# Combine weights of an expert layer from per-partition scalars, with the gate parts one chunk forward in DVE's order

## The chip, the cores and the metric

The kernel runs on one core of one Trainium2 chip. The metric is the device time of one execution in microseconds (us); lower is better. PE is the matmul engine, ACT the scalar engine, DVE the vector engine, POOL the GpSimd engine and SP the engine that only issues DMAs here.

## What is computed

One decoder layer on x of shape (8, 56, 128): causal self-attention with 16 heads and rotary keys and queries, a cross-attention by random features over a context of 1500 tokens, and a feed-forward layer with a shared expert and 8 routed ones. The change lies in the last part:

```python
logits = x_flat @ W_router                        # 8 experts
probs = sigmoid(logits)
topk_probs, topk_idx = top_k(probs, 2)
topk_probs = topk_probs / (sum(topk_probs) + 1e-6)
combine = zeros((N, E)).at[arange(N)[:, None], topk_idx].add(topk_probs)
out = sq_relu(x_flat @ W_sh_up) @ W_sh_down
for e in range(E):
    out = out + combine[:, e:e+1] * (sq_relu(x_flat @ W_up[e]) @ W_down[e])
```

## The kernel before

The 448 tokens lie as 4 pairs of 2 batches; a pair is a tile of 128 partitions (2 x 64 slots, 56 used). In the last stage the hidden width of the 9 experts (shared one first) is cut into 36 chunks of 128, numbered c = 0 to 35, four to an expert. Every product is made of three matmuls on high and low halves, so a chunk takes three matmuls up (L468, L469, L472) and three down.

A chunk goes through the engines so: PE `up(c)` into one of five banks; ACT `relu` (L661); DVE `hidden` (L1016), which squares it into `craw`; ACT `hidden_high` (L668), the high half `hh`; then `hidden_low`, the low half `hl`, on DVE (L794) or, for chunks with c % 8 in 1, 3 and 7, on POOL (L720); PE `down`, whose third matmul (L472) reads the low half. The first three chunks are done earlier for 6 of 8 batches, which is why the code numbers the work of chunk c as `nth(c) = c + 3` and why the operations of chunks 0 to 2 are only 112 columns wide here, those of later chunks 448. Each engine takes its instructions in program order, and the order in each is written out by hand:

- **DVE**, for each c: `hidden` of chunk c, `hidden_low` of chunk c - 1 (unless it is POOL's), one of four gate parts, and at c = 7, 11, ... `expert_out`, which multiplies an expert's sum by its weights `cb` (L1072). The gate parts are `choose_probs` (a memset, 1 + exp and its reciprocal), `choose_top` (the 8 largest of 8 values per pair, and their indices), `choose_share` and `choose_weights`. They run at c = 1, 2, 3 and 4. The last instruction of `choose_weights` (L1113) raises `cmb`.
- **ACT**, for each c: `relu` of chunk c, `hidden_high` of chunk c - 1, at c = 3, 11 and 19 the high half of six chunks of late weights (`weights_high`, L590), and at c = 6 the copy of the turned weights out of PSUM (`cT`, L571).
- **POOL**, for each c: `hidden_low` of chunk c if it is POOL's, `add_expert` (L763), and at c = 3, 11 and 19 the low half of six chunks of weights (`weights_low`, L720, 768 columns).
- **PE**, for each c: `down` of chunk c, `up` of chunk c + 5, and at c = 3 behind them the wait for `cmb` and four transposes of the weights into `X0` (L555).
- **SP** waits for `cT`, stores the weights to DRAM (`share`), and loads each expert's row back, broadcast over 128 partitions (`cb`), which DVE first needs in `expert_out` at c = 11.

`ACT`'s copy of `cT` waits for PE's transposes. `own(name)` is DVE's wait for its own earlier results; DVE needs it wherever one instruction reads what another just wrote.

Of the kernel before, what the change touches and what calls it, by code (L numbers as in the profile page):

```python
# [9 lines left out]
ALU = mybir.AluOpType  # L10
# [14 lines left out]
PAIRS = B // 2  # L25
# [33 lines left out]
def decoder_layer(nc, pack128, wqcat, pack32, ctx_nat, ctx_tr, w_up, w_down, share, out):  # L59
    with ExitStack() as stack:  # L60
        def sb(name, shape, dt=F32):
            return stack.enter_context(nc.sbuf_tensor(name, shape, dt))
# [44 lines left out]
        rfq = sb("rfq", [GR * M, 128])  # L107
        proj4 = sb("proj4", [128, GR, M])
        rf = sb("rf", [128, GL])
        rft = sb("rft", [128, 2, CT, M])  # L110
        kvs = sb("kvs", [GR * M, B, D + 1])
        hh, hl = sb("hh", [128, 4, NT], F32R), sb("hl", [128, 4, NT], F32R)
        den = sb("den", [128, 2])
        x2 = sb("x2", [128, PAIRS, 128])
        y3 = sb("y3", [128, 128])
        y3T = sb("y3T", [128, PAIRS, 128])
        y3h, y3l = sb("y3h", [128, PAIRS, 128], F32R), sb("y3l", [128, PAIRS, 128], F32R)
        gate = sb("gate", [128, 3, PAIRS, E])
        top = sb("top", [128, PAIRS, 8])
        topi = sb("topi", [128, PAIRS, 8], U32)  # L120
        topf = sb("topf", [128, PAIRS, 2])
        tden = sb("tden", [128, 3, PAIRS])
        sel = sb("sel", [128, 5, PAIRS, E])

# [34 lines left out]
        def nth(c):  # L159
            return c + AHEAD  # L160
# [18 lines left out]
        def col(name):  # L179
            a, n = COL[name]  # L180
            return pk[:, a:a + n]
# [10 lines left out]
        s_w = [sem("s_w0"), sem("s_w1")]  # L192
        names = """pads ln_stat ln_mean ln_eps ln_pow y1 yT qc kvtok kvcp kvsq kvss kvms kvpow kvn kvtp kvnT v vv
            pq pk rq rk qadd kadd qtp ktp qT kT sc idm smx sub prb ptp pT pv rsum atn atp atT wo x1 y2 y2tp y2T
            pj rfqp rfq xo den drec x2 y3 y3tp y3T y3l cs rf rft ck kvs wh wl lg en one prbs topv topx topf dsum drc selc cmb
            cmtp cT up rl h hh hlv hlp dn ot acc0 accp ftp fin""".split()
        S = {n: sem("s_" + n) for n in names}

# [369 lines left out]
        def _(act):  # L568
            def copy(dst, src, after, n, done, scale=1.0):
                act.wait_ge(S[after], n)  # L570
                act.activation(dst, src, ACT.Copy, scale=scale).then_inc(S[done], 1)  # L571

            def flat(a):
                return a.rearrange("p a b -> p (a b)")
# [12 lines left out]
            def weights_high(k):  # L587
                act.wait_ge(s_w[k % 2], 16 * (k // 2 + 1))
                j = k % NPC
                act.activation((wuh if k < NPC else wdh)[:, j * PIECE:(j + 1) * PIECE, :], wraw[:, k % 2, :, :],  # L590
                               ACT.Copy).then_inc(S["wh"], 1)
# [64 lines left out]
            def relu(n):  # L656
                c, t = piece(n), span(n)
                act.wait_ge(S["up"], n + 1)
                if n >= 2:
                    act.wait_ge(S["h"], n - 1)  # L660
                act.activation(rl[n % 2][:, t], ubank[c % UB][:, t], ACT.Relu).then_inc(S["rl"], 1)  # L661

            def hidden_high(n):
                c, t = piece(n), span(n)
                act.wait_ge(S["h"], n + 1)
                if c >= 4:
                    act.wait_ge(S["dn"], c - 3)
                act.activation(hh[:, c % 4, t], hf[:, c % 4, t], ACT.Copy).then_inc(S["hh"], 1)  # L668


            p = PAIRS - 1
# [17 lines left out]
            for c in range(1, NCH):  # L689
                relu(nth(c))  # L690
                hidden_high(nth(c - 1))
                if c in LATE_AT:
                    weights_high(2 * NPC - LATE + LATE_AT.index(c))
                if c == 6:
                    copy(flat(cT[:, :, :]), X0[0:E, :], "cmtp", 1, "cT")
            hidden_high(nth(NCH - 1))

# [77 lines left out]
        def _(v):  # L775
            count = {}

            def step(ins, name):

                ins.then_inc(S[name], 1)  # L780
                count[name] = count.get(name, 0) + 1

            def own(name):

                v.wait_ge(S[name], count[name])

            def bcast(a, shape):
                return a.unsqueeze(len(a.shape)).broadcast_to(shape)
# [220 lines left out]
            def hidden(n):  # L1009

                c, t = piece(n), span(n)
                v.wait_ge(S["rl"], n + 1)
                if c >= 4:
                    v.wait_ge(S["hh"], nth(c - 4) + 1)
                    wait_low(v, nth(c - 4))
                step(v.scalar_tensor_tensor(out=hf[:, c % 4, t], in0=ubank[c % UB][:, t], scalar=0.0, in1=rl[n % 2][:, t],  # L1016
                                            op0=ALU.max, op1=ALU.mult), "h")

            def hidden_low(n):
                c, t = piece(n), span(n)  # L1020
                if on_pool(c):
                    return
                v.wait_ge(S["hh"], n + 1)
                if c >= 4:
                    v.wait_ge(S["dn"], c - 3)
                step(low(hl[:, c % 4, t], hf[:, c % 4, t], hh[:, c % 4, t]), "hlv")

            p = PAIRS - 1
# [28 lines left out]
            def expert_out(e):  # L1057

                v.wait_ge(S["dn"], CHUNKS * (e + 1))
                if e == 0:  # L1060
                    step(v.tensor_copy(accv, tok(obank[0][:, 0:NT])), "acc0")
                    return
                v.wait_ge(s_cb[e > 2], 16 * (2 if e <= 2 else E - 2))
                if e == E:
                    for k in range(2):
                        b = slice(k * B // 2, (k + 1) * B // 2)
                        step(v.tensor_tensor(end[:, b, 0:T], tok(obank[e % 2][:, 0:NT])[:, b, :], tok(cb[:, e - 1, :])[:, b, :],
                                             ALU.mult), "ot")
                    return
                if e >= 3:  # L1070
                    v.wait_ge(S["accp"], e - 2)
                step(v.tensor_tensor(ot[:, e % 2, :], obank[e % 2][:, 0:NT], cb[:, e - 1, :], ALU.mult), "ot")  # L1072


            shape = [128, PAIRS, E]
# [16 lines left out]
            def choose_share():  # L1092
                own("topx")
                step(v.tensor_copy(topf[:, :, :], topi[:, :, 0:2]), "topf")
                step(v.tensor_tensor(tden[:, 0, :], top[:, :, 0], top[:, :, 1], ALU.add), "dsum")
                own("dsum")
                step(v.tensor_scalar(tden[:, 1, :], tden[:, 0, :], TOPK_EPS, None, ALU.add), "dsum")
                own("dsum")
                step(v.reciprocal(tden[:, 2, :], tden[:, 1, :]), "drc")
                own("topf")  # L1100
                iota = col("iota").unsqueeze(1).broadcast_to(shape)
                for k in range(2):
                    step(v.tensor_tensor(sel[:, k, :, :], iota, bcast(topf[:, :, k], shape), ALU.is_equal), "selc")

            def choose_weights():
                own("selc")
                for k in range(2):
                    step(v.tensor_tensor(sel[:, 2 + k, :, :], sel[:, k, :, :], bcast(top[:, :, k], shape), ALU.mult), "selc")
                own("selc")
                step(v.tensor_tensor(sel[:, 0, :, :], sel[:, 2, :, :], sel[:, 3, :, :], ALU.add), "selc")  # L1110
                own("selc")
                own("drc")
                step(v.tensor_tensor(sel[:, 4, :, :], sel[:, 0, :, :], bcast(tden[:, 2, :], shape), ALU.mult), "cmb")  # L1113

            for c in range(NCH):
                hidden(nth(c))
                if c == NCH - 1:
                    expert_out(c // CHUNKS - 1)
                if c >= 1:
                    hidden_low(nth(c - 1))  # L1120
                if 1 <= c <= 4:
                    (choose_probs, choose_top, choose_share, choose_weights)[c - 1]()
                if c % CHUNKS == CHUNKS - 1 and CHUNKS < c < NCH - 1:
                    expert_out(c // CHUNKS - 1)
            hidden_low(nth(NCH - 1))
# [60 lines left out]
```

## Time and profile before

| | us |
|---|---|
| time, median of 3 runs | 140.61 (140.28 to 140.88) |
| the profiled execution | 140.75 |
| its span in the trace | 139.0 |
| PE busy | 125.1 (90%) |
| DVE busy | 102.0 (73%) |
| ACT busy | 74.3 (53%) |
| POOL busy | 55.7 (40%) |

Times in the rows are counted from the start of the span. A row of the order of time gives the start, the duration, the engine and line, what is written and read, and in brackets how long the engine sat idle before it and for whom. An instruction's duration includes the time for which it was held after it had started.

### The profile page before, as it was taken

How to read it: one execution, taken by the hardware profiler on the slowest of the kernel's cores; microseconds unless marked ns; L12 is line 12 of the kernel's file. 1: busy time of each engine (PE TensorE's matmuls, PEld its weight loads, DVE VectorE, ACT ScalarE, POOL GpSimd, SP SyncE). 2: the span in 40 equal slices, each digit the busy share in tenths (PEclk: the TensorE clock that was granted, in tenths of full speed). 3: DMA queues.
4: the chain of work that ended last, by engine and by line, in shares of the span. 5: the costliest groups of instructions: out<-in, count | busy, mean ns of one | idle time of the engine just before them, and what ended most of it. 6: DMA issues, size and time to landing. Idle time of an engine off the chain costs nothing.

```text
span 139.0 us, 3148 instructions
## 1 busy us (share of the span) xinstructions
PE 125.1 (90%) x1177; PEld 92.7 (67%) x1177; DVE 102.0 (73%) x253; ACT 74.3 (53%) x160; POOL 55.7 (40%) x54
## 2 busy tenths in 40 slices
PE   4977999999999999999988979969998999999872
PEld 2343687576846866485856858739976887898551
DVE  0616595875767839675683776999799999999972
ACT  3031155627564392718354436658965896786800
POOL 6303005131906065512301141443395769862740
PEclk9999999999999999999999999999999999999999
DMA  4899993489798879850300000000891000000002
GB/s 131 259 311 421 406 424 157 153 276 326 245 322 309 323 230 311 309 183 5 111 3 5 0 0 2 5 0 7 222 349 67 0 2 5 0 2 2 0 0 75
DMA packets 6199, 20.70 MB, mean 149 GB/s; under 512 B 776, under 2 KB 2344, under 8 KB 6184
## 3 DMA queue, kind: packets, MB, share of 16 engines
q1 hardware_dynamic: 6184, 20.50, 42.9%
q8 instruction: 9, 0.15, 0.4%
q14 instruction: 6, 0.05, 0.1%
HBM read 20.22 MB, written 0.28 MB: 148 GB/s over the span
## 4 chain that ended last, share of the span: by engine, by line
PE 52%; DVE 22%; issue 8%; ACT 6%; DMA 6%; SPq 3%; DVEq 0%; POOL 0%; ACTq 0%
DMA craw<-ctx_tr 6%; DVE hl L794 6%; PE RA L416 5%; PE K L275 4%; PE C L263 3%; PE RB L393 3%; DVE craw L1016 3%; PE RB L311 2%; ACT hh L668 2%; ACT pT L571 2%; PE C L472 2%; PE RB L437 2%; PE RA L419 2%; PE K L472 2%; PE RB L315 2%
## 5 line engine op out<-in xcount | busy, mean ns | idle before, releaser
L668 ACT ACTIVATE hh<-craw 128x448 fp32r<-128x448 f32 (+2 forms) x39 | 21.2, 546 | 13.1 <-DVE craw L1016 12.9
L720 POOL TENSOR_TENSOR hl<-craw,hh 128x448 fp32r<-128x448 f32 (+2 forms) x14 | 15.8, 1126 | 23.4 <-ACT hh L668 23.4
L794 DVE TENSOR_TENSOR hl<-craw,hh 128x448 fp32r<-128x448 f32 (+2 forms) x25 | 21.1, 848 | 1.1
L720 POOL TENSOR_TENSOR wul<-wraw,wuh 128x768 fp32r<-128x768 f32 x6 | 10.9, 1816 | 25.2 <-ACT wuh L590 25.2
L720 POOL TENSOR_TENSOR wdl<-wraw,wdh 128x768 fp32r<-128x768 f32 x6 | 11.8, 1958 | 7.4 <-ACT wdh L590 7.4
L709 POOL TENSOR_TENSOR rstd<-vpe,mhalf 128x1 f32<-128x1 f32 (+1 forms) x9 | 5.4, 598 | 15.3 <-DVE vpe L816 15.2
L472 PE MATMUL C<-hl,wdh 128*128 128x448 f32 (+2 forms) x23 | 9.1, 395 | 2.1 <-DVE hl L794 1.3
L571 ACT ACTIVATE qT<-RA 128x1024 f32<-128x1024 f32 x4 | 4.1, 1024 | 12.4 <-PE RA L303 12.4
L1016 DVE SCALAR_TENSOR_TENSOR craw<-RA,rt 128x448 f32<-128x448 f32 (+2 forms) x17 | 9.5, 562 | 1.5 <-ACT rt L661 1.5
L275 PE MATMUL K<-craw,rft 128*32 128x129 f32 x192 | 10.1, 281 | 0.0
L661 ACT ACTIVATE rt<-RA 128x448 f32<-128x448 f32 (+2 forms) x17 | 8.2, 488 | 2.7 <-PE RA L472 2.7
L416 PE MATMUL RA<-kT,qT 64*64 64x56 f32 x256 | 9.1, 221 | 0.0
L763 POOL TENSOR_TENSOR kT<-kT,qT 128x448 f32<-128x448 f32 x7 | 8.8, 1252 | 0.7 <-DVE qT L1072 0.7
L416 PEld LDWEIGHTS RA<-kT,qT 64*64 64x64 f32 x256 | 8.1, 135 | 1.4 <-issue 1.1
L624 ACT ACTIVATE pr<-sm 128x448 f32<-128x448 f32 x8 | 4.6, 578 | 7.3 <-DVE sm L977 7.3
L1016 DVE SCALAR_TENSOR_TENSOR craw<-RB,rt 128x448 f32<-128x448 f32 (+2 forms) x15 | 8.5, 579 | 0.0
L472 PEld LDWEIGHTS C<-hl,wdh 128*128 128x128 f32 x23 | 4.3, 188 | 5.8 <-DVE hl L794 3.2
L263 PE MATMUL C<-craw,pk 128*32 128x384 f32 x64 | 7.0, 497 | 1.2 <-DMA craw<-ctx_tr 1.2
L468 PE MATMUL C<-hh,wdh 128*128 128x448 f32 (+2 forms) x23 | 8.0, 349 | 0.0
L975 DVE TENSOR_REDUCE mx<-RA 128x8 f32<-128x448 f32 x8 | 5.0, 625 | 4.1 <-PE RA L419 3.9
L469 PE MATMUL C<-hh,wdl 128*128 128x448 f32 (+2 forms) x23 | 8.0, 347 | 0.0
L275 PEld LDWEIGHTS K<-craw,rft 128*32 128x32 f32 x192 | 5.8, 109 | 2.8 <-issue 2.5
(166 smaller groups left out, 315.4 us busy)
## 6 DMA issues: line engine op xcount, KB each, us to landing
craw<-ctx_nat SPq DMA_DIRECT2D x8, 780.0 KB, 5.2
craw<-ctx_tr SPq DMA_DIRECT2D x8, 768.0 KB, 6.8
wraw<-w_up SPq DMA_DIRECT2D x6, 384.0 KB, 6.6
wraw<-w_down SPq DMA_DIRECT2D x6, 384.0 KB, 3.5
craw<-share SPq DMA_DIRECT2D x8, 224.0 KB, 4.6
pk<-pack SPq DMA_DIRECT2D x1, 388.0 KB, 5.7
pk<-pack SPq DMA_DIRECT2D x1, 256.0 KB, 2.7
out<-y SPq DMA_DIRECT2D x2, 128.0 KB, 1.7
```

The costliest lines, as they stand in the source:

```text
L263: mm = pe.matmul(C0[M * g:M * (g + 1), 0:GL], col("proj"), ctxtv[:, b % RING, g, :], start=True, stop=True)
L275: mm = pe.matmul(K0[M * g:M * (g + 1), 0:D + 1], rft[:, b % 2, j, :], tiles(b)[:, j, 0:D + 1], start=(j < GR), stop=(j >= CT - GR))
L416: mm = pe.matmul(RA[i * SLOT:(i + 1) * SLOT, o, j * T:(j + 1) * T], qT[r, j, i * SLOT:(i + 1) * SLOT], kT[r, j, i * SLOT:i * SLOT + T], st ...
L468: pe.matmul(bank, wh, xh, start=first, stop=False)
L469: pe.matmul(bank, wl, xh, start=False, stop=False)
L472: return pe.matmul(bank, wh, xl, start=False, stop=last)
L661: act.activation(rl[n % 2][:, t], ubank[c % UB][:, t], ACT.Relu).then_inc(S["rl"], 1)
L668: act.activation(hh[:, c % 4, t], hf[:, c % 4, t], ACT.Copy).then_inc(S["hh"], 1)
L720: pool.tensor_tensor(dst, src, high.bitcast(F32), ALU.subtract).then_inc(S[done], 1)
L763: pool.tensor_tensor(accv, accv, ot[:, e % 2, :].rearrange("p (b t) -> p b t", b=B), ALU.add).then_inc(S["accp"], 1)
L794: return v.tensor_tensor(dst, src, h.bitcast(F32), ALU.subtract)
L1016: step(v.scalar_tensor_tensor(out=hf[:, c % 4, t], in0=ubank[c % UB][:, t], scalar=0.0, in1=rl[n % 2][:, t], op0=ALU.max, op1=ALU.mult), "h")
```

## The change

There are two edits. First, the combine weights: before, two comparisons with the experts' numbers (L1103), two multiplications by the two largest probabilities (L1108), their sum (L1110) and a multiplication by the reciprocal of the denominator (L1113), each over all four pairs at once (32 columns). After, the two probabilities are multiplied by the reciprocal once (`topw`, 8 columns, a wait for the reciprocal in front of it), then one instruction for each of 4 pairs and 2 places compares and multiplies, with the index and the weight as per-partition scalars (8 instructions of 8 columns), and one sum over 32 columns raises `cmb`. Second, the four gate parts run at c = 0, 1, 2 and 3 of DVE's loop where they ran at c = 1 to 4, and ACT's copy of `cT` stands at c = 5 where it stood at c = 6.

```diff
+        topw = sb("topw", [128, PAIRS, 2])
...
-                if c == 6:
+                if c == 5:
                     copy(flat(cT[:, :, :]), X0[0:E, :], "cmtp", 1, "cT")
...
                 step(v.reciprocal(tden[:, 2, :], tden[:, 1, :]), "drc")
+                own("drc")
+                step(v.tensor_tensor(topw[:, :, :], top[:, :, 0:2], bcast(tden[:, 2, :], [128, PAIRS, 2]), ALU.mult), "topw")
+
+            def choose_weights():
                 own("topf")
-                iota = col("iota").unsqueeze(1).broadcast_to(shape)
-                for k in range(2):
-                    step(v.tensor_tensor(sel[:, k, :, :], iota, bcast(topf[:, :, k], shape), ALU.is_equal), "selc")
-
-            def choose_weights():
+                own("topw")
+                for p in range(PAIRS):
+                    for k in range(2):
+                        step(v.tensor_scalar(sel[:, k, p, :], col("iota"), topf[:, p, k:k + 1], topw[:, p, k:k + 1],
+                                             ALU.is_equal, ALU.mult), "selc")
                 own("selc")
-                for k in range(2):
-                    step(v.tensor_tensor(sel[:, 2 + k, :, :], sel[:, k, :, :], bcast(top[:, :, k], shape), ALU.mult), "selc")
-                own("selc")
-                step(v.tensor_tensor(sel[:, 0, :, :], sel[:, 2, :, :], sel[:, 3, :, :], ALU.add), "selc")
-                own("selc")
-                own("drc")
-                step(v.tensor_tensor(sel[:, 4, :, :], sel[:, 0, :, :], bcast(tden[:, 2, :], shape), ALU.mult), "cmb")
+                step(v.tensor_tensor(sel[:, 4, :, :], sel[:, 0, :, :], sel[:, 1, :, :], ALU.add), "cmb")
...
-                if 1 <= c <= 4:
-                    (choose_probs, choose_top, choose_share, choose_weights)[c - 1]()
+                if c <= 3:
+                    (choose_probs, choose_top, choose_share, choose_weights)[c]()
```

## Rows read from the trace of the kernel before

**Rows 1.** The page: the length of the span.
```profile
span 139.0 us, 3148 instructions
```

**Rows 2.** Stretches of the last stage: length, then each engine's busy us, clock, DMA.
```profile
88.00:93.00 5.00, 3.44 (x19) 2.50 (x18) 4.86 (x15) 2.24 (x6) 2.92 (x2) 1.00 0.00 0
93.00:102.50 9.50, 9.44 (x47) 8.33 (x46) 8.60 (x16) 8.57 (x19) 4.01 (x4) 1.00 0.49 139
102.50:134.00 31.50, 28.92 (x131) 23.29 (x130) 30.54 (x44) 22.16 (x46) 22.13 (x17) 1.00 0.08 30
```

**Rows 3.** The chain that ended last: start us, us, engine, tile and line.
```profile
88.81 1.22 DVE sel L1103 x2
90.56 1.36 DVE sel L1108 x2
...
93.49 0.47 PE K L472
```

**Rows 4.** DVE in order of time, chunks 1 to 5 and the gate parts.
```profile
85.46 0.28 DVE L1016 SCALAR_TENSOR_TENSOR craw<-RA,rt 128x112 f32<-128x112 f32 x1
...
86.00 0.11 DVE L1078 MEMSET kT<- 128x64 f32 x1
...
86.45 0.21 DVE L1016 SCALAR_TENSOR_TENSOR craw<-RB,rt 128x112 f32<-128x112 f32 x1
86.58 0.36 DVE L1087 MAX8 top<-gate 128x8 f32<-128x8 f32 x4
...
87.54 0.61 DVE L1016 SCALAR_TENSOR_TENSOR craw<-RB,rt 128x448 f32<-128x448 f32 x1
88.06 0.27 DVE L794 TENSOR_TENSOR hl<-craw,hh 128x112 fp32r<-128x112 f32 x1
88.24 0.17 DVE L1094 CAST topf<-topi 128x8 f32<-128x8 uint32 x1
...
88.71 0.18 DVE L1099 RECIPROCAL tden<-tden 128x4 f32<-128x4 f32 x1
...
92.17 0.19 DVE L1113 TENSOR_TENSOR sel<-sel,tden 128x32 f32<-128x32 f32 x1
92.28 0.62 DVE L1016 SCALAR_TENSOR_TENSOR craw<-RA,rt 128x448 f32<-128x448 f32 x1
92.82 0.61 DVE L794 TENSOR_TENSOR hl<-craw,hh 128x448 fp32r<-128x448 f32 x1
```

**Rows 5.** POOL in order of time, behind chunk 3's high half.
```profile
88.83 1.14 POOL L720 TENSOR_TENSOR hl<-craw,hh 128x448 fp32r<-128x448 f32 x1 [2.27 <-ACT hh L668]
89.93 1.82 POOL L720 TENSOR_TENSOR wdl<-wraw,wdh 128x768 fp32r<-128x768 f32 x1
```

**Rows 6.** ACT in order of time: chunks 2 to 4, and the copy of the weights.
```profile
86.69 0.30 ACT L668 ACTIVATE hh<-craw 128x112 fp32r<-128x112 f32 x1 [0.19 <-DVE craw L1016]
...
87.63 0.53 ACT L661 ACTIVATE rt<-M 128x448 f32<-128x448 f32 x1
88.18 0.58 ACT L668 ACTIVATE hh<-craw 128x448 fp32r<-128x448 f32 x1
...
93.42 0.57 ACT L571 ACTIVATE kT<-X 8x512 f32<-8x512 f32 x1
```

**Rows 7.** DVE beside POOL: one line's durations (min/median/max ns), and single instructions.
```profile
L1103 DVE TENSOR_TENSOR sel<-pk,topf x2: 159/650/1140, 88.8 to 88.9; 128x32 f32<-128x32 f32 x2
...
36.64 1.82 POOL L720 TENSOR_TENSOR wul<-wraw,wuh 128x768 fp32r<-128x768 f32 x1
...
37.77 0.78 DVE L819 TENSOR_SCALAR y<-x,mv,rstd 128x128 f32<-128x128 f32 x1
```

**Rows 8.** DVE in order of time: four instructions with two per-partition scalars, and a cast.
```profile
6.13 1.12 DVE L819 TENSOR_SCALAR y<-pk,mv,rstd 128x128 f32<-128x128 f32 x4 [1.22 <-POOL rstd L709]
7.16 0.22 DVE L791 CAST identr<-pk 128x128 fp32r<-128x128 f32 x1
```

**Rows 9.** DVE in order of time: the first expert's weighting, at c = 11.
```profile
100.39 0.62 DVE L1072 TENSOR_TENSOR qT<-K,craw 128x448 f32<-128x448 f32 x1 [0.50 <-DMA craw<-share]
```

More of the change, by code:

```diff
@@ L194, in decoder_layer @@
             pq pk rq rk qadd kadd qtp ktp qT kT sc idm smx sub prb ptp pT pv rsum atn atp atT wo x1 y2 y2tp y2T
-            pj rfqp rfq xo den drec x2 y3 y3tp y3T y3l cs rf rft ck kvs wh wl lg en one prbs topv topx topf dsum drc selc cmb
+            pj rfqp rfq xo den drec x2 y3 y3tp y3T y3l cs rf rft ck kvs wh wl lg en one prbs topv topx topf dsum drc topw selc cmb
             cmtp cT up rl h hh hlv hlp dn ot acc0 accp ftp fin""".split()
```

## The prediction, made blind

> **What bounds the kernel now.** I read the chain of work that ended last first, then the three stretches of the last stage, then DVE, POOL and ACT in order of time around the gate. The chain runs through DVE from 85.8 to 93.4 us: the comparisons hold it for 1.22 us and the multiplications for 1.36 us, and at 93.49 it passes to PE with the third matmul of chunk 4's `down` [rows 3]. In the stretch from 88 to 93 DVE is busy for 4.86 of 5.00 us and PE for only 3.44; from 93 to 102.5 PE is busy for 9.44 of 9.50; from 102.5 to 134 DVE has 30.54 and PE 28.92 of 31.50, so both are near full and the work passes round between them [rows 2]. Whatever moves the point at 93.49 therefore moves what follows. Nothing outside the loop resets it but the DMA of the weights, for which DVE waited 0.50 us at 100.39 [rows 9].
>
> Why do four small instructions take 2.6 us? The two comparisons have one form, yet one took 159 ns and the other 1140 ns [rows 7]. The long one ended at 90.03 [rows 3], just behind POOL's low half of chunk 3, which ran from 88.83 to 89.97; the long multiplication ended with POOL's weights, which ran from 89.93 to 91.75 [rows 3, 5]. DVE was held by POOL, for about 1.0 us and 1.15 us. The gate's cost is not arithmetic but where it falls against POOL's two instructions, which stand back to back. The question is where they fall after the change.
>
> The Trainium skill ("SBUF — State Buffer", section "SBUF: two separate sides") states that DVE and POOL share a port pair, taken for a whole instruction by whichever starts first, and that it concerns DVE instructions with two SBUF inputs or in a two-port mode. The held comparisons and multiplications agree with the first part.
>
> **Step 1, what comes ahead of the weights.** I follow the new order on DVE with the old durations.
> - `choose_probs` takes 0.45 us (86.00 to 86.45 [rows 4]). It moves ahead of chunk 1's `hidden`, into an idle 0.1 to 0.2 us, so that `hidden` starts at about 85.75 in place of 85.46. The exponential that it waits for was ready at that time; no one else is held by that wait but chunk 1's `hidden`, and I cost it at nothing. Were it late, all below would move by as much.
> - `choose_top` takes 0.96 us (86.58 to 87.54) and now stands ahead of chunk 2's `hidden`, which starts at about 87.16 in place of 86.45 [rows 4].
> - `choose_share` loses the comparisons: from the cast at 88.24 to the end of the reciprocal at 88.89 is 0.65 us [rows 4]. It gains `topw`, which waits for the reciprocal; as an 8-column instruction it takes about 0.16, like the short comparison [rows 7], and holds DVE for about 0.1. Chunk 2's `hidden` to the cast is 0.13, so the cast is at 87.29, `topw` at 87.96, and chunk 3's `hidden` at about 88.05 in place of 87.54.
> - Chunk 2's low half follows 0.53 later at 88.58, and `choose_weights` 0.18 behind that at 88.76 (the spacing of 88.06 to 88.24 [rows 4]).
>
> **Step 2, when POOL starts.** Chunk 3's `hidden` ends at 88.66. ACT's high half of chunk 2 moves from 86.69 to 87.40, its next `relu` from 87.63 to 88.34, and chunk 3's high half can start about 0.45 later, at 88.79, ending at 89.37 [rows 6]. POOL starts 0.07 behind it (88.76 to 88.83 [rows 5, 6]), at 89.44, holds DVE until about 90.58, and goes straight on with the weights until about 92.36 [rows 5]. So `choose_weights` has 0.68 us before POOL's first instruction.
>
> **Step 3, the eight two-step instructions.** The trace has this form only with 128 columns: four in a row take 1.12 us [rows 8], of which the last is 0.344, so one starts 0.26 us behind the other. The cast of 128 columns took 0.22 [rows 8]; the two scalars seem to cost about 0.12. For 8 columns I take off the streaming. The held one at 37.77 ended at 38.55, 0.09 behind POOL's end at 38.46 [rows 7], so that streaming 128 columns takes at most 0.09, and what is left is a spacing of 0.17 to 0.26; I take 0.20. The lower bound is the spacing of the four 8-column MAX8, (0.36 - 0.15) / 3 = 0.07 [rows 4]; the upper one is 0.26 itself. At 0.20 the instructions start at 88.76, 88.96, 89.16 and 89.36; the fifth falls at 89.56, behind POOL's start. That this form is held by POOL is the row at 37.77: 0.78 us in place of 0.344 [rows 7, 8]. The fifth is let through at about 90.60, POOL's weights follow at 90.54, and the sixth is held until about 92.41. Seven and eight end at about 92.88, the sum (0.19, as L1113 [rows 4]) at about 93.10, against 92.36 before. Both holds stay, and ten small instructions (with `topw`) take the place of six.
>
> By the Trainium skill ("VectorE: DVE Perf Modes", section "The TRN2 errata") a DVE instruction on SBUF costs 58 cycles plus the columns, an estimate of some 65 ns here, though the same section adds that measured fixed costs are nearer to 150 cycles. With 65 ns all eight would start by 89.22, which is the first rival below; no row here has a DVE instruction so cheap but the 0.07 of MAX8.
>
> **Step 4, what is then late.** Chunk 4's `hidden`, which stood ahead of the old `choose_weights`, now stands behind the new one and starts 0.11 behind the sum's start, at 93.02 (92.17 to 92.28 [rows 4]); chunk 5's at 93.55. ACT's high half of chunk 4 ends at 94.25, the low half follows on DVE at 94.29 in place of 92.82 [rows 4], and the third matmul of `down` at 94.96 in place of 93.49 [rows 3]: 1.47 us later. PE now waits longer for this than it gains by its transposes. ACT's copy of `cT` stands one place earlier in its order but starts about 94.15 in place of 93.42 [rows 6], and it stands ahead of chunk 6's `relu`, which adds some 0.4 us to DVE's lag. SP has nothing queued ahead of the store. The weights land 0.7 us later, while DVE asks for them some 1.7 us later; so the 0.50 us of idle time at 100.39 [rows 9] goes, and DVE's lag falls back to about 1.2. PE, with 0.06 us of slack to 102.5 [rows 2], keeps its 1.47.
>
> **The sum.** The lag in the loop that follows is 1.2 to 1.5 us; I take 1.4. The span goes from 139.0 [rows 1] to 140.4, and with the 1.75 us outside it (140.75 - 139.0) the profiled execution to 142.15. The median before is 0.14 under its profiled execution, so I forecast 142.0.
>
> **Rivals.**
> - **The weights are done before POOL starts, and it ends below 140.6.** This needs that the eight instructions and the sum start within the 0.68 us: a spacing under 0.08. Or that they aren't held by POOL at 8 columns, and the sum, let through when POOL's first instruction ends at 90.58, gets in ahead of its second. Then `cmb` is at 90.7 at the latest, and PE finds the weights when it gets to them. The gain is not the whole 1.7 us, for chunk 4's low half on DVE has two SBUF inputs, as the held ones, and is held by POOL's weights until 92.36. It ends at 92.98 against 93.43: 0.45 us. That gives 140.2, and 139.6 if the 0.50 of [rows 9] also comes through. For it: MAX8's 0.07. Against: the same form's 0.26. Chance 0.2.
> - **The lag is swallowed in the stretch from 102.5 to 134.** DVE is held by POOL there several times, and a shift of 1 us lets the two meet otherwise; PE has 2.6 us of idle time in it [rows 2]. If two such holds go, the time is 140.6 to 141.2. Against: the same shift can add holds as well. Chance 0.13.
> - **Only the sum is held by POOL's weights.** The eight go through unheld at 0.20, end at 90.44, and the sum starts a little behind 90.58, between the two POOL instructions or behind the second. In the latter case `cmb` is at 92.55 and the lag 0.9: 141.5. Chance 0.07, on the slow side.
> - **Nothing gets faster or slower,** because `cmb` comes when POOL lets go in both orders. The part that speaks against it is chunk 4's `hidden`, which was done in the shadow of POOL before and waits now. This is in the second rival's range.
>
> **How the numbers follow.** The forecast has 0.6. Its own range is 141.3 to 142.8: the lag of 0.8 (the last two-step instructions at 0.07) to 2.1 (at 0.26, and one more hold). The full range reaches to 140.0 for most of the first and all of the second rival. A measurement of this kernel can tell about 0.5% from no change, so faster means below 139.9, slower above 141.3. Faster: 0.13, the lower part of the first rival and some luck with holds. Same: 0.2. Slower: 0.67.
>
> **What would show it.** In the profile after: the first two-step instruction at about 88.8, four or five short ones, then one of about 1.0 us that ends with POOL's low half of chunk 3 and one of about 1.8 us that ends with POOL's weights; PE idle for over 1 us ahead of L555; chunk 4's `hidden` behind the sum at 93; no DVE wait for the DMA at L1072. It is wrong if all of them are short, if POOL's L720 for chunk 3 starts behind the sum, or if chunk 4's low half is the one held.

## The result and the profile after

| | before | after |
|---|---|---|
| median time, us | 140.44 (139.72 to 140.88, 4 runs) | 141.80 (141.53 to 141.98, 4 runs) |
| ratio to the kernel before | | 1.0095 (95% interval 1.0066 to 1.0125) |
| the profiled execution, us | 140.75 | 141.53 |
| its span, us | 139.0 | 139.7 |
| first `hidden` of the last stage to the end of the span | 139.0 - 85.12 = 53.9 | 139.7 - 85.01 = 54.7 |

The changed kernel is slower by 0.9%. Its median of 141.8 lies 0.2 under the forecast. Its profiled execution was the lowest of its four, and the one of the kernel before lies above that kernel's median, so the medians are 1.36 us apart and the two profiled executions 0.78. The last line of the table is the steadier measure, and I use it below as "the stage": two profiled executions of the changed kernel, at different times, gave 54.7 both times, and two of the kernel with the new order alone gave 52.6 and 52.7. So the stage is longer by 0.8 us, with spans that are given to 0.1; the starts of DVE's instructions, given to 0.01, put it at 0.88 us (the last `hidden` starts at 130.86 before and at 131.63 after, and the stage at 85.12 and 85.01). The rest of the time before it varied by up to 1.1 us between kernels whose code there is the same (`hidden` of chunk 0 started between 84.56 and 85.61).

DVE in order of time in the changed kernel, where [rows 4] show the kernel before:

```profile
88.44 0.27 DVE L795 TENSOR_TENSOR hl<-craw,hh 128x112 fp32r<-128x112 f32 x1
88.62 4.17 DVE L1109 TENSOR_SCALAR sel<-pk,topf,topw 128x8 f32<-128x8 f32 x8
92.83 0.19 DVE L1112 TENSOR_TENSOR sel<-sel 128x32 f32<-128x32 f32 x1
92.94 0.62 DVE L1017 SCALAR_TENSOR_TENSOR craw<-M,rt 128x448 f32<-128x448 f32 x1
93.48 0.61 DVE L1017 SCALAR_TENSOR_TENSOR craw<-RA,rt 128x448 f32<-128x448 f32 x1
94.21 0.63 DVE L795 TENSOR_TENSOR hl<-craw,hh 128x448 fp32r<-128x448 f32 x1
95.11 0.62 DVE L1017 SCALAR_TENSOR_TENSOR craw<-RA,rt 128x448 f32<-128x448 f32 x1 [0.28 <-ACT rt L662]
```

POOL in the same stretch, as [rows 5]:

```profile
89.26 1.15 POOL L721 TENSOR_TENSOR hl<-craw,hh 128x448 fp32r<-128x448 f32 x1 [2.52 <-ACT hh L669]
90.37 1.82 POOL L721 TENSOR_TENSOR wdl<-wraw,wdh 128x768 fp32r<-128x768 f32 x1
```

And the durations of the eight instructions (min/median/max in ns):

```profile
L1109 DVE TENSOR_SCALAR sel<-pk,topf,topw x8: 279/285/1860, 88.6 to 92.5; 128x8 f32<-128x8 f32 x8
```

The eight take 4.17 us between them, although six of them last 0.28. The two long ones are the fourth and the fifth, here in two short windows of the same view:

```profile
89.20 1.24 DVE L1109 TENSOR_SCALAR sel<-pk,topf,topw 128x8 f32<-128x8 f32 x1
90.36 1.86 DVE L1109 TENSOR_SCALAR sel<-pk,topf,topw 128x8 f32<-128x8 f32 x1
```

Each ended 0.03 us behind one of POOL's two instructions, which begin 0.64 us behind the first of the eight. By the recorded starts the fourth began 0.06 us ahead of POOL and was held all the same. Chunk 4's `hidden`, which ran ahead of the multiplications before, stands behind the sum, and its low half starts at 94.21 where it started at 92.82 [rows 4].

The stretches, as [rows 2]: length, busy us of PE, PE's weight loads, DVE, ACT and POOL, granted clock, DMA share and GB/s.

```profile
88.00:93.00 5.00, 2.87 (x14) 1.89 (x12) 4.97 (x12) 1.62 (x4) 2.93 (x2) 1.00 0.00 0
93.00:102.50 9.50, 8.87 (x38) 7.77 (x39) 8.83 (x17) 8.32 (x18) 2.32 (x2) 0.82 0.40 107
102.50:134.00 31.50, 30.28 (x144) 25.68 (x142) 30.31 (x46) 23.56 (x48) 24.18 (x18) 1.00 0.11 40
```

PE loses another 0.57 us of work from 88 to 93. Something not forecast is in the second row: a granted clock of 0.82. The DMA wait of [rows 9] is gone:

```profile
101.55 0.61 DVE L1073 TENSOR_TENSOR qT<-K,craw 128x448 f32<-128x448 f32 x1
```

### The profile page after: what moved, and what is told of

It reads as the page before. It is cut to its first block, busy times and chain, and to the rows that moved or that the text cites. A ratio compares the mean times of both kernels' runs of the same rounds, so it can differ in the third digit from the quotient of the medians.

```text
span 139.7 us, 3152 instructions
## 1 busy us (share of the span) xinstructions
PE 125.3 (90%) x1177; PEld 93.8 (67%) x1177; DVE 103.0 (74%) x257; ACT 74.3 (53%) x160; POOL 56.4 (40%) x54
## 4 chain that ended last, share of the span: by engine, by line
PE 54%; DVE 21%; issue 7%; DMA 6%; ACT 6%; SPq 4%; POOL 0%; DVEq 0%; ACTq 0%
DMA craw<-ctx_tr 6%; PE RA L417 5%; DVE hl L795 4%; PE K L276 4%; PE C L264 3%; PE RB L394 3%; DVE sel L1109 3%; DVE craw L1017 2%; PE RB L312 2%; ACT pT L572 2%; PE RB L438 2%; PE RA L420 2%; ACT hh L669 2%; PE C L473 2%; PE K L469 2%
## 5 line engine op out<-in xcount | busy, mean ns | idle before, releaser
L795 DVE TENSOR_TENSOR hl<-craw,hh 128x448 fp32r<-128x448 f32 (+2 forms) x25 | 20.6, 828 | 1.0
```

The lines of the kernel that those rows point to most:

```text
L795: return v.tensor_tensor(dst, src, h.bitcast(F32), ALU.subtract)
```

## The experiments

| kernel | median, us | before beside it | ratio (95% interval) | stage, us |
|---|---|---|---|---|
| before | | | | 53.9 |
| changed, first time | 141.80 | 140.44 | 1.0095 (1.0066 to 1.0125) | 54.7 |
| changed, again | 141.53 | 140.49 | 1.0065 (1.0038 to 1.0092) | 54.7 |
| new form alone | 141.22 | 140.57 | 1.0039 (1.0008 to 1.0071) | 54.9 |
| new order alone | 139.57 | 140.57 | 0.9907 (0.9875 to 0.9939) | 52.7 |
| new order alone, again | 139.35 | 140.49 | 0.9928 (0.9900 to 0.9956) | 52.6 |
| changed, experts' numbers in PSUM | 139.22 | 140.57 | 0.9899 (0.9861 to 0.9937) | 52.7 |
| changed, 13 matmuls in PE's wait | 142.27 | 140.57 | 1.0105 (1.0062 to 1.0148) | 55.5 |
| changed, 6 matmuls in PE's wait | 141.26 | 140.78 | 1.0031 (1.0011 to 1.0051) | 54.8 |
| the same, again | 141.63 | 140.49 | 1.0085 (1.0052 to 1.0118) | 54.7 |
| changed, copy of `cT` back at c = 6 | 142.11 | 140.78 | 1.0104 (1.0071 to 1.0136) | 54.9 |
| changed, POOL's weights behind chunk 7 | 141.06 | 140.78 | 1.0029 (1.0012 to 1.0047) | 54.4 |
| new order, transposes at c = 2 | 139.26 | 140.78 | 0.9910 (0.9879 to 0.9940) | 52.2 |
| the same, POOL's weights behind chunk 7 | 138.94 | 140.49 | 0.9886 (0.9850 to 0.9923) | 52.3 |

A ratio and its interval are worked out from the single executions of both kernels; it is not the quotient of the two medians. A stage is that of one profiled execution.

My theory: what the gate costs is set by which of its DVE instructions start behind POOL's (or, as seen above, within 0.06 us ahead of it), and the new form loses because eight of them at 0.2 us don't fit ahead. The rivals: the order itself costs; the per-partition scalars are what is held, whatever the input; the clock is what costs.

### The form alone

```diff
 changed kernel, with the gate parts and the copy put back:
-                if c <= 3:
-                    (choose_probs, choose_top, choose_share, choose_weights)[c]()
+                if 1 <= c <= 4:
+                    (choose_probs, choose_top, choose_share, choose_weights)[c - 1]()
...
-                if c == 5:
+                if c == 6:
                     copy(flat(cT[:, :, :]), X0[0:E, :], "cmtp", 1, "cT")
```

> Only the new way to build the weights; the gate parts stay at c = 1 to 4 and the copy at c = 6. Theory (the form of eight short instructions is what POOL can hold more often, and ten instructions cost more than six): POOL's two instructions lie at 88.8 to 90.0 and 89.9 to 91.8 as in the kernel before, choose_weights starts near 89.6, its first instruction is held to 90.0, its second to 91.8, six more at 0.2 follow, and the sum ends near 93.3 against 92.36. Time 0.7 to 1.1 us above the kernel before. Rival (the new form is no dearer, the new order alone is what costs): within 0.3 us of the kernel before.

The stage is 1.0 us longer than before (54.9 against 53.9), inside the 0.7 to 1.1 that were expected; the median is 0.65 us above that of the kernel before, just under them. DVE in order of time:

```profile
88.71 1.07 DVE L1102 TENSOR_TENSOR topw<-top,tden 128x8 f32<-128x8 f32 x1
89.71 0.61 DVE L1017 SCALAR_TENSOR_TENSOR craw<-M,rt 128x448 f32<-128x448 f32 x1
90.24 2.69 DVE L1109 TENSOR_SCALAR sel<-pk,topf,topw 128x8 f32<-128x8 f32 x8
92.96 0.19 DVE L1112 TENSOR_TENSOR sel<-sel 128x32 f32<-128x32 f32 x1
```

POOL held `topw` for 0.9 us, where I had expected its first instruction to hold one of the eight, and its second held one of the eight for 1.05. The holds are as long as before; the eight cost what is left. The first rival, that the form is no dearer, falls.

### The order alone

The kernel before with the opposite of the two edits above: the old six instructions at c = 0 to 3, the copy at c = 5.

> Only the new order (gate parts at c = 0 to 3, the copy at c = 5), with the old six instructions. Theory (what counts is whether the gate is through before POOL's low half of chunk 3 starts): chunk 3's hidden starts near 88.1, the two multiplications, the sum and the last multiplication take some 0.7 us from 88.8 and start before POOL's instruction near 89.4, none is held, the weights are done near 89.5, PE does not wait for them; chunk 4's low half on DVE is held by POOL's weights until 92.3. Time 0.4 to 1.0 us below the kernel before. Rival (moving three chunks' hidden back behind the gate is what costs): the time is above the kernel before by 0.5 us or more.

DVE in order of time, and then POOL:

```profile
88.90 0.29 DVE L1108 TENSOR_TENSOR sel<-sel,top 128x32 f32<-128x32 f32 x2
89.22 0.19 DVE L1110 TENSOR_TENSOR sel<-sel 128x32 f32<-128x32 f32 x1
89.44 0.19 DVE L1113 TENSOR_TENSOR sel<-sel,tden 128x32 f32<-128x32 f32 x1
89.55 0.62 DVE L1016 SCALAR_TENSOR_TENSOR craw<-M,rt 128x448 f32<-128x448 f32 x1
90.09 0.61 DVE L1016 SCALAR_TENSOR_TENSOR craw<-RA,rt 128x448 f32<-128x448 f32 x1
90.82 2.15 DVE L794 TENSOR_TENSOR hl<-craw,hh 128x448 fp32r<-128x448 f32 x1
```

```profile
89.56 1.15 POOL L720 TENSOR_TENSOR hl<-craw,hh 128x448 fp32r<-128x448 f32 x1 [2.52 <-ACT hh L668]
```

The last of the gate starts 0.12 us ahead of POOL and nothing of it is held. The two multiplications take 0.29 us, against 1.36 in [rows 3]. Chunk 4's low half is held for 1.5 us instead, as expected. The stage is 1.2 us shorter, more than the 0.4 to 1.0 expected; the median is 1.0 below. The order is a gain; the form costs 54.7 - 52.7 = 2.0 us in the new order, and 1.0 in the old.

### What makes the new instructions wait for POOL

```diff
             def choose_top():
+                step(v.tensor_copy(X0[:, 400:408], col("iota")), "iot")
                 own("prbs")
...
+                own("iot")
                 own("topf")
...
-                        step(v.tensor_scalar(sel[:, k, p, :], col("iota"), topf[:, p, k:k + 1], topw[:, p, k:k + 1],
+                        step(v.tensor_scalar(sel[:, k, p, :], X0[:, 400:408], topf[:, p, k:k + 1], topw[:, p, k:k + 1],
```

> The changed kernel, but the experts' numbers are copied once to PSUM (8 columns, in choose_top) and the eight two-step instructions read them there; the two scalars stay in SBUF. Theory (an instruction with one SBUF tensor is held because it also uses the path that POOL needs, and with its input in PSUM it does not): all eight take under 0.4 us, none is held, and they end near 90.5; the sum, with two SBUF inputs, gets through near 90.6 or, if it misses the gap between POOL's two instructions, near 92.4. Time 0.3 to 1.6 us below the changed kernel. Rival (it is the per-partition scalars in SBUF that are held): one instruction of about 1 us and one of about 1.8 us among the eight as before, time as the changed kernel.

DVE in order of time, then POOL, then the eight instructions' durations:

```profile
88.77 1.64 DVE L1111 TENSOR_SCALAR sel<-X,topf,topw 128x8 f32<-128x8 f32 x8
90.44 0.19 DVE L1114 TENSOR_TENSOR sel<-sel 128x32 f32<-128x32 f32 x1
```

```profile
89.41 1.14 POOL L721 TENSOR_TENSOR hl<-craw,hh 128x448 fp32r<-128x448 f32 x1 [2.60 <-ACT hh L669]
90.51 1.83 POOL L721 TENSOR_TENSOR wdl<-wraw,wdh 128x768 fp32r<-128x768 f32 x1
```

```profile
L1111 DVE TENSOR_SCALAR sel<-X,topf,topw x8: 277/281/283, 88.8 to 90.1; 128x8 f32<-128x8 f32 x8
```

POOL runs beside them for a microsecond and none is longer than 283 ns, though both scalars still come from SBUF. So POOL holds such an instruction when its tensor comes from SBUF, and not when only its scalars do. One extra copy and a different memory for 8 columns are worth 2.0 us of the stage and turn the changed kernel into one that is 1.0% faster than before; that is more than the 0.3 to 1.6 us expected. The sum, with two SBUF inputs, lasted 0.19 although it started at 90.44, with POOL's first instruction running to 90.55; it was 0.07 ahead of the second, which is luck. This is the other case of the prediction's first rival, in which POOL doesn't hold the eight: priced at 140.2 or 139.6, measured 139.22. The Trainium skill ("VectorE: DVE Perf Modes", section "Why PSUM operands drop a tier") states that reading one tensor two elements at a time takes both SBUF read ports and that DVE has only one for PSUM, and ("SBUF — State Buffer", section "SBUF: two separate sides") that an instruction in such a mode shares a port pair with POOL, which only one of the two can have at a time. No run here shows the ports; that none of the eight was held with its input in PSUM agrees with the two together.

### The clock

In the changed kernel PE was granted the lower of its two clocks (1.2 in place of 2.4 GHz) for some 3 us behind its wait for the weights. Before the weights arrived it had 1.53 us without work, and 0.55 us more behind the transposes; then matmuls of 448 columns started 0.37 us apart in place of 0.20. PE in order of time, and then the stretch of the low clock, in which PE was busy for 2.97 of 3.00 us until the clock rose again:

```profile
93.08 0.60 PE L556 MATMUL X<-pk,sel 128*8 128x128 f32 x4 [1.53 <-DVE sel L1112]
94.23 0.74 PE L469 MATMUL K<-hh,wdh 128*128 128x448 f32 x1 [0.55 <-ACT hh L669]
94.77 0.57 PE L470 MATMUL K<-hh,wdl 128*128 128x448 f32 x1
95.14 0.57 PE L473 MATMUL K<-hl,wdh 128*128 128x448 f32 x1
```

```profile
94.20:97.20 3.00, 2.97 (x8) 2.60 (x9) 2.72 (x5) 3.00 (x7) 0.00 (x0) 0.51 0.03 5
```

Two kernels fill the wait, by a line ahead of it (the comment is mine):

```diff
                 if c == 3:
+                    keep_warm(WARM_CMB)        # 13, then 6
                     pe.wait_ge(S["cmb"], 1)
```

> The changed kernel, with 13 matmuls of 128 columns on a free bank in front of PE's wait for the weights, which fill the 1.5 us that PE waits. Theory (the halved clock from 94 to 97 us came from this idle time and costs PE about 1.4 us, of which something reaches the end): the granted clock stays at 1.0, chunk 5's third matmul of down comes near 96.4 in place of 97.3, and the time is 0.3 to 1.0 us below the changed kernel. Rival (PE's lag is swallowed in the DVE-bound stretch behind it): the clock stays at 1.0 and the time is within 0.2 us of the changed kernel.

Thirteen were too many: they took 3.06 us and pushed the transposes from 93.08 to 94.42, and the stage is 0.8 us longer. The granted clock stayed at 1.0, but with the transposes so late the run says nothing on what the lower clock costs.

> The changed kernel with 6 matmuls of 128 columns in front of PE's wait for the weights; the 13 of the run before took 3.1 us, so 6 should take about 1.4 and end before the weights come. Theory (PE's lag from the halved clock reaches the end): the granted clock stays at 1.0 from 94 to 97 us, and the time is 0.3 to 1.0 us below the changed kernel. Rival (DVE sets the pace behind it, and PE catches up anyway): the clock stays at 1.0, chunk 5's third matmul of down comes near 96.5 in place of 97.3, and the time is within 0.2 us of the changed kernel.

Six took 1.50 us and left 0.20 us of waiting. The clock stayed at 1.0, and the stage is 54.8, no shorter than with the halved clock. Yet the median was 0.85 us below that of the kernel with the copy put back (below), which was measured beside it, while their stages differ by 0.1. That spoke for the clock as a cost, so I measured both directly.

> The changed kernel once more, on the same chip as the one with 6 matmuls in PE's wait, to compare the two directly. Theory (DVE sets the pace, so the halved clock costs nothing at the end): its time is within 0.3 us of that kernel's, and both are 0.4 to 1.2 us above the kernel before. Rival (the halved clock costs what the two medians seemed to differ by): 0.5 to 1.0 us above that kernel.

> The changed kernel with 6 matmuls of 128 columns in PE's wait for the weights, beside the changed kernel itself. Theory: as above, within 0.3 us of it, with a clock of 1.0. Rival: 0.5 to 1.0 us below it.

Side by side the changed kernel had 141.53 and the one with six matmuls 141.63, as the theory has it, so the earlier difference was not the clock's. Nor do the single executions of the changed kernel show a price: of the twelve here three had a mean granted clock of 1.00 and nine one of 0.985 to 0.988, and the median of both groups is 141.53. With six matmuls all 19 executions had 0.998 or more, so what fills the wait does keep the clock up. The second profile of the changed kernel settles it: in that execution the clock stayed at 1.0 with the same idle time in front, PE was ahead by 0.95 us for a while, and the stage was 54.7 again. PE in order of time, and the stretch:

```profile
93.10 0.60 PE L556 MATMUL X<-pk,sel 128*8 128x128 f32 x4 [1.54 <-DVE sel L1112]
94.25 0.47 PE L469 MATMUL K<-hh,wdh 128*128 128x448 f32 x1 [0.55 <-ACT hh L669]
...
96.34 0.47 PE L473 MATMUL K<-hl,wdh 128*128 128x448 f32 x1
```

```profile
94.20:97.20 3.00, 2.95 (x12) 2.16 (x13) 2.69 (x5) 3.00 (x8) 0.00 (x0) 1.00 0.03 5
```

Here the third matmul of chunk 5's `down` starts at 96.34, with the halved clock at 97.29. DVE's instructions stand at the same times in both to 0.04 us, for instance `hidden` of chunk 6 at 95.11 and 95.13. PE's delay ended in slack: the third matmul of chunk 11's `down` started at 102.12 in the kernel before, at 103.77 in the changed one at full clock and at 104.57 with the lower clock, but that of chunk 17's at 111.09, 111.85 and 111.86.

### Each part of the lag

> The changed kernel with ACT's copy of cT put back from c = 5 to c = 6. Theory (the earlier place of the copy pays, because the weights then land before DVE asks for them): chunk 6's hidden comes some 0.35 us earlier than in the changed kernel, but the copy starts near 95.0 in place of 94.1, the weights land near 101.9, and DVE waits for them again for 0.5 to 0.8 us at L1073; time 0.1 to 0.5 us above the changed kernel. Rival (the copy in front of chunk 6's relu is what keeps DVE back): time 0.2 to 0.5 us below it.

```diff
-                if c == 5:
+                if c == 6:
                     copy(flat(cT[:, :, :]), X0[0:E, :], "cmtp", 1, "cT")
```

Chunk 6's `hidden` came without its 0.28 us of waiting (94.83), the copy started at 95.06, and DVE waited for the weights again, but only 0.20 us:

```profile
101.94 0.62 DVE L1073 TENSOR_TENSOR qT<-K,craw 128x448 f32<-128x448 f32 x1 [0.20 <-DMA craw<-share]
```

The stage is 0.2 us longer. The direction is as the theory has it and the size at its low end; the wait was less than half of the smallest one expected, as the weights landed near 101.9 but DVE got there late for other reasons (it waited 0.47 us for ACT just before). This profile had the lower clock too, 0.51 from 94.9 to 98.3 us.

> The changed kernel with POOL's low half of the late weights moved from c = 3 to behind chunk 7's low half. Theory (each of POOL's two instructions holds one of the eight): the one near 89.3 still holds one of them for about 1 us, the hold of 1.8 us is gone, the sum ends near 91.5 in place of 93.0 and chunk 4's low half starts near 92.7 in place of 94.2; the weights' low half now stands near 97 us and holds chunk 8's low half there by up to 1.5 us; time 0.1 to 1.2 us below the changed kernel. Rival (the second long one of the eight has another cause): it stays at 1.8 us.

The comments in this cut are mine.

```diff
                 if c % CHUNKS == CHUNKS - 1 and c >= 3 * CHUNKS - 1:
                     add_expert(c // CHUNKS - 1)
-                if c in LATE_AT:                       # (3, 11, 19)
-                    weights_low(2 * NPC - LATE + LATE_AT.index(c))
+                if c in LOW_AT:                        # (7, 11, 19)
+                    weights_low(2 * NPC - LATE + LOW_AT.index(c))
```

DVE in order of time:

```profile
88.83 2.59 DVE L1110 TENSOR_SCALAR sel<-pk,topf,topw 128x8 f32<-128x8 f32 x8
91.46 0.19 DVE L1113 TENSOR_TENSOR sel<-sel 128x32 f32<-128x32 f32 x1
...
97.67 1.88 DVE L796 TENSOR_TENSOR hl<-craw,hh 128x448 fp32r<-128x448 f32 x1
```

The eight are shorter by 4.17 - 2.59 = 1.58 us, which was the second hold, so its cause was POOL's weights. Most of it, 1.26 us, comes back at chunk 8, whose low half takes 1.88 in place of 0.62, and the stage gains 0.3.

### Versions that beat both

> The old six instructions in the new order, and PE's wait for the weights with its four transposes moved from c = 3 to c = 2. In the run with the new order alone ACT waited 1.53 us for these transposes in front of chunk 6's relu, and DVE then 0.39 us for that relu. Theory (this wait gave back the 0.46 us that chunk 4's low half had gained): ACT's wait goes, DVE's too, and the time is 0.2 to 0.6 us below the new order alone, 1.2 to 1.8 below the kernel before. Rival (the gain is lost again in the holds behind 102 us): within 0.15 us of the new order alone.

With the new order alone ACT waited 1.53 us for PE's transposes in front of chunk 6's `relu`. With PE's wait and transposes at c = 2 (`if c == 2:` in front of `pe.wait_ge(S["cmb"], 1)`) this is gone, and chunk 6's `hidden` follows chunk 4's low half without a wait:

```profile
90.34 2.16 DVE L794 TENSOR_TENSOR hl<-craw,hh 128x448 fp32r<-128x448 f32 x1
92.42 0.61 DVE L1016 SCALAR_TENSOR_TENSOR craw<-RA,rt 128x448 f32<-128x448 f32 x1
```

The stage is 52.2, 0.5 us shorter than with the order alone, inside the 0.2 to 0.6 expected. The medians, 139.26 and 139.57, were taken at different times and don't separate the two.

> The new order alone once more, beside the kernel below. Theory and rival as for the run with PE's transposes at c = 2: the new order alone is 0.8 to 1.6 us below the kernel before.

This repeat of the new order alone gave 139.35, 1.14 us below the kernel before, and a stage of 52.6.

> The new order with the old six instructions, PE's transposes at c = 2, and POOL's low half of the late weights behind chunk 7's low half. Theory (each hold by POOL that is taken away near chunk 4 comes back where POOL's instruction then stands, less what is idle there): chunk 4's low half takes 0.6 us in place of 2.2, a hold of over 1 us stands near chunk 8, and the time is 0.1 to 0.6 us below the kernel with the transposes at c = 2 alone, so 1.5 to 2.2 below the kernel before. Rival (the hold moves and nothing is gained): within 0.2 us of the kernel with the transposes alone, 1.2 to 1.6 below the kernel before.

This has both edits, the transposes at c = 2 and `LOW_AT` as above. DVE in order of time:

```profile
90.10 0.63 DVE L795 TENSOR_TENSOR hl<-craw,hh 128x448 fp32r<-128x448 f32 x1
...
94.94 1.90 DVE L795 TENSOR_TENSOR hl<-craw,hh 128x448 fp32r<-128x448 f32 x1
```

The hold of 1.5 us at chunk 4 is gone, and one of 1.3 stands at chunk 8. DVE led the kernel with the transposes alone by 1.2 us up to there and was 0.1 behind it after. The stage is 52.3, 0.1 longer than without: in this setting all of it comes back, and by the stage the rival holds; the median, 1.55 us below the kernel before, lies in the ranges of both. Its median is the lowest measured, 138.94, 1.1% below the kernel before, but the stage gives no reason to prefer it to the kernel with the transposes at c = 2.

## Why the prediction was right, and where its size was off

The mechanism and its place were as forecast; what it does to the end of the kernel was not. Times of the changed kernel are given here plus 0.11 us, since its stage began that much earlier.

- **Step 1 and 2.** The first two-step instruction was put at 88.76 and came at 88.73; POOL was put at 89.44 and came at 89.37. The 0.68 us between them was 0.64. In that time three instructions ran short, where the forecast had four or five: the fourth, put at 89.36, was the first to be held, although its recorded start was 0.06 us ahead of POOL's. That whoever starts first is not held, as the prediction has it, does not come out at 0.06 us; the last instruction of the gate with the new order alone, 0.12 ahead, and the sum with the input in PSUM, 0.07 ahead, were not held.
- **Step 3.** The spacing was taken as 0.20, from a row with 128 columns. With their input in PSUM, where nothing holds them, it is (1.64 - 0.28) / 7 = 0.19. The estimate of 65 ns for such an instruction from the Trainium skill ("VectorE: DVE Perf Modes", section "The TRN2 errata") is not borne out: durations of 277 to 287 ns and a spacing of 0.19 us were measured. There were two holds, of about 1 and 1.6 us; the sum ended at 93.13 where 93.10 was forecast. That this agrees to 0.03 is partly chance: POOL's weights let go 0.08 us earlier than forecast, and three instructions came behind them in place of two.
- **Step 4.** Chunk 4's low half was put at 94.29 and came at 94.32; the third matmul behind it was put at 94.96 and came, at full clock, at 94.99 (94.91, with that execution's shift of 0.08), with the lower clock at 95.25. DVE's lag was put at 1.47 with some 0.4 on top from chunk 6 on, and at 1.7 where DVE asks for the weights; at chunk 6 it was 1.87 (95.22 against 93.35, the start in the kernel before). The wait for the DMA went, and the lag at L1073 was 1.27 where 1.2 was forecast.
- **The sum** is where the size was off: I took 1.4 us for the loop behind it, between DVE's 1.2 and PE's 1.47, and the stage shows 0.9. PE's 1.47 was the wrong one of the two to lean on: by the third matmuls of `down`, PE's lag was 1.7 at chunk 11 at full clock and 2.6 with the lower one, and 0.9 in both from chunk 17 on. It is DVE's lag that reaches the end. And DVE's lag fell by another 0.4 in the stretch behind, to 0.88.
- **The number** came nearer than the mechanism earns. The median of 141.80 is 1.36 us above that of the kernel before, close to the 1.4 of the sum, while the stage accounts for 0.9; measured again, the medians were 1.04 apart. What makes up the rest of the 1.36 is not shown. The bounds of the range are also up to 0.1 us off their own terms: lags of 0.8 and 2.1 give 141.4 and 142.7.

The last 0.4 us lies where the second rival looked for it, in the holds from 102.5 us on, and is part of its size. These are the low halves of chunks 12, 13, 14 and 16 on DVE, first in the kernel before, then in the changed one:

```profile
102.19 1.36 DVE L794 TENSOR_TENSOR hl<-craw,hh 128x448 fp32r<-128x448 f32 x1
...
104.01 1.73 DVE L794 TENSOR_TENSOR hl<-craw,hh 128x448 fp32r<-128x448 f32 x1
...
106.19 0.61 DVE L794 TENSOR_TENSOR hl<-craw,hh 128x448 fp32r<-128x448 f32 x1
...
108.51 1.19 DVE L794 TENSOR_TENSOR hl<-craw,hh 128x448 fp32r<-128x448 f32 x1
```

```profile
103.45 0.71 DVE L795 TENSOR_TENSOR hl<-craw,hh 128x448 fp32r<-128x448 f32 x1
...
104.62 1.04 DVE L795 TENSOR_TENSOR hl<-craw,hh 128x448 fp32r<-128x448 f32 x1
...
106.12 1.74 DVE L795 TENSOR_TENSOR hl<-craw,hh 128x448 fp32r<-128x448 f32 x1
...
109.56 0.90 DVE L795 TENSOR_TENSOR hl<-craw,hh 128x448 fp32r<-128x448 f32 x1
```

Before, they sum to 4.89 us, after to 4.39. From chunk 18 on the two kernels run in step, 0.9 apart. The same happens with the new order alone: its stage leads by 0.2 us at chunk 8, by 0.8 at L1072, where the DMA wait of 0.5 is gone, and by 1.2 from chunk 18 on. With the new form alone the wait stays (0.51 us), the holds stay (1.34 and 1.72 at chunks 12 and 13), and the lag of 1.0 us at chunk 8 is the 1.0 at the end. So 1.0 of the 1.2 us that the order gains comes not from the place where it was made but from the weights' earlier landing and the pattern of holds behind it. The second rival's reason, that a shift of 1 us lets DVE and POOL meet otherwise, does not fit: the new form alone is 1.0 us late and keeps the old holds. The new ones (at most 0.7, then 1.04, 1.74 and 0.90) stand in all twelve other profiles, with leads of up to 1.2 us at chunk 12 and with lags of up to 2.1. What sets the twelve apart is that DVE waited at most 0.20 us for the weights, and 0.50 or 0.51 in the two with the old holds. So the two go together; no run took the DMA wait away alone, so that it is the cause is not shown.

The first rival named the right point: the new order alone is that case, with the last instruction of the gate starting 0.12 us ahead of POOL. It was priced at 140.2, or 139.6 with the DMA wait gone; measured 139.4 to 139.6. What failed there is only its condition for this form: 0.19 us from one instruction to the next, where under 0.08 was needed, and two holds.

## What to carry to other kernels

Before cutting a row of small DVE instructions finer, count how many of them will start while POOL works on SBUF, or just ahead of it: each hold lasts until POOL's instruction ends, and a row of eight can be caught by two of them. Where the instruction has one tensor input, putting that into PSUM takes it out of POOL's way for the price of one copy. And follow a lag on the engine that has no slack: it was DVE's, not PE's, that reached the end, and where the wait for the weights went, it and the holds behind it brought the end 1.0 us forward both times: a lag of 1.9 us became 0.9, and a lead of 0.2 became 1.2.

## What was not expected of the hardware

- An instruction of 8 columns with two per-partition scalars takes 277 to 287 ns and follows its like after 0.19 us, with its input in SBUF or in PSUM; a comparison of 32 columns without them took 159 ns [rows 7].
- After 1.53 us without a matmul, four small transposes and 0.55 us more of idle time, the granted clock was 0.51 from 94.2 to 97.2 us in one execution of the changed kernel and 1.00 in another with the same idle time (1.54 and 0.55). With six matmuls in the wait it was 1.00 in both profiled executions.
- The recorded start doesn't settle who goes first. In all seven profiles with the new order and the eight reading SBUF, the fourth started 0.06 us ahead of POOL's instruction and was held until that ended.
